# Splitting the copy of the transposed attention probabilities between VectorE and ScalarE in two fused transformer layers

**Profile.** The page is one execution under the profiler, slowest core; times in us unless marked ns, Lnnn a source line. Parts: engine busy times, 40 slices in busy tenths (PEclk is TensorE's granted clock), DMA queues, the critical chain, the costliest instruction groups (busy, mean ns, idle before and its releaser), DMA issues. The chain is left out here.

```text
span 5731.4 us, 65583 instructions
## 1 busy us (share of the span) xinstructions
PE 4783.9 (83%) x21952; PEld 3192.2 (56%) x21952; DVE 3975.5 (69%) x6438; ACT 3146.1 (55%) x5768; POOL 2193.9 (38%) x1157
## 2 busy tenths in 40 slices
PE   5898986999677777777579999999958999989996
PEld 3666664777422222222256666667646666666664
DVE  6888884332488888888577777777737777777773
ACT  4545553444455656556356566556635656656654
POOL 0222121332366767667323333333322433333433
PEclk8999998999798999999799999999979999999998
DMA  1000001000000000000100000000010000000000
GB/s 50 26 29 29 29 23 72 19 0 0 14 8 15 11 15 15 12 14 15 58 4 16 16 12 12 16 12 12 12 40 4 19 20 20 16 23 20 16 19 23
DMA packets 32823, 112.38 MB, mean 20 GB/s; under 512 B 4816, under 2 KB 5776, under 8 KB 32144
## 3 DMA queue, kind: packets, MB, share of 16 engines
q1 hardware_dynamic: 32528, 108.71, 5.1%
HBM read 66.75 MB, written 41.94 MB: 19 GB/s over the span
## 5 line engine op out<-in xcount | busy, mean ns | idle before, releaser
L1241 POOL TENSOR_TENSOR mb_h<-mb_h,mb_crow 128x1024 f32<-128x1024 f32 x256 | 670.7, 2622 | 386.9 <-DVE mb_h L1181 386.9
L1810 DVE CUSTOM_DVE_ANT_0 tr_work<-tr_ps,tr_mask 128x256 f32<-128x256 f32 (+1 forms) x1024 | 337.8, 386 | 512.2 <-issue 511.8
L1671 ACT ACTIVATE tr_work<-tr_work,tr_nmax 128x256 f32<-128x256 f32 (+1 forms) x1024 | 480.7, 471 | 347.4 <-DVE tr_nmax L1810 345.9
L2008 POOL TENSOR_TENSOR tr_work<-tr_work 128x512 f32<-128x512 f32 x256 | 327.9, 1303 | 723.8 <-DVE tr_work L1839 723.8
L1181 DVE TENSOR_TENSOR_SCAN mb_h<-mb_abar,mb_ps 128x1024 f32<-128x1024 f32 x256 | 585.3, 2286 | 15.4 <-issue 2.8
L954 PE MATMUL mb_ps<-mb_h,mb_ident 128*128 128x512 f32 x1024 | 549.8, 665 | 0.8 <-POOL mb_h L1241 0.8
L565 POOL TENSOR_TENSOR rw_k2l<-rw_k2f,rw_k2h 128x1024 fp32r<-128x1024 f32 x64 | 168.3, 2630 | 735.9 <-ACT rw_k2h L354 735.9
L942 PE MATMUL mb_ps<-mb_rows,mb_pick 96*128 96x512 bf16 x512 | 162.6, 401 | 322.9 <-DVE mb_ps L1174 316.4
L1951 POOL TENSOR_TENSOR tr_hidl<-tr_work,tr_hidh 128x512 fp32r<-128x512 f32 x192 | 246.2, 1296 | 433.9 <-ACT tr_hidh L1700 429.2
L1470 PE MATMUL tr_ps<-tr_ident,tr_work 128*128 128x128 f32 x1792 | 254.9, 284 | 117.4 <-DVE tr_work L1904 117.0
L1904 DVE TENSOR_SCALAR tr_work<-tr_work,tr_rinv 128x256 f32<-128x256 f32 (+1 forms) x1024 | 338.3, 394 | 9.0
(11 more groups left out here) (283 smaller groups left out, 12268.0 us busy)
## 6 DMA issues: line engine op xcount, KB each, us to landing
rw_xin<-x_dram SPq DMA_DIRECT2D x16, 512.0 KB, 3.4
rw_xo<-x_dram SPq DMA_DIRECT2D x16, 512.0 KB, 3.5
x_rw<-rw_xo SPq DMA_DIRECT2D x16, 512.0 KB, 2.6
X<-x_rw SPq DMA_DIRECT2D x16, 512.0 KB, 3.2
x_mid<-X SPq DMA_DIRECT2D x16, 512.0 KB, 2.7
z_mid<-mb_z SPq DMA_DIRECT2D x16, 512.0 KB, 2.6
tr_zin<-z_mid SPq DMA_DIRECT2D x16, 512.0 KB, 3.3
z_next<-tr_zf SPq DMA_DIRECT2D x16, 512.0 KB, 3.1
```

The source lines that it names most:

```text
L1241: nc.gpsimd.tensor_tensor(hst[st % DEEP][:], hst[st % DEEP][:], crow[st % ROWS][:].unsqueeze(1).broadcast_to([P, CH, T]), ALU.mult).then_i ...
L1671: last = nc.scalar.activation(prob[:, n, first:], prob[:, n, first:], ACT.Exp, scale=-1.0, bias=nmax[:, n:n + 1], accum_out=rsum[:, n:n + 1])
L1810: nc.vector.tensor_tensor_reduce(prob[:, n, first:], both_banks[:, n, first:], mask[:, first:], -1.0, 3.0e38, ALU.add, ALU.min, nmax[:, n: ...
L2008: last = nc.gpsimd.tensor_tensor(dst[:, :, e], dst[:, :, e], src[:, :, 1 - e], ALU.add)
```

**Timings so far.**

| | value |
|---|---|
| median of three runs | 5735.9 us |
| the profiled execution, its own time | 5733.31 us |
| its span in the profile | 5731.4 us |
| mean granted TensorE clock over the span | 0.946 of full |
| PE, DVE, ACT, POOL busy, share of the span | 83%, 69%, 55%, 38% |
| first transformer layer, 2850 to 4240 us: PE, DVE, ACT busy | 1226.95, 964.64, 814.23 us of 1390 |
| second transformer layer, 4240 to 5640 us: PE, DVE, ACT busy | 1227.49, 992.89, 834.36 us of 1400 |

**Reference program.**

```python
# 16 sequences of 512 tokens, 256 channels; HEADS = 8, DIM_HEAD = 64, WINDOW = 128, DEPTH = 2
def local_attention(q, k, v):
    ...                                   # every window sees itself and the window before it
    sim = jnp.einsum('bhwid,bhwjd->bhwij', bq, bk)
    sim = jnp.where(mask, -jnp.finfo(sim.dtype).max, sim)
    attn = jax.nn.softmax(sim, axis=-1)
    out = jnp.einsum('bhwij,bhwjd->bhwid', attn, bv)

def _layer(x, wqkv, qs, ksc, wo, lg, lb, w1, b1, w2, b2):
    h = shift_token(x)
    q, k, v = jnp.split(h @ wqkv, 3, axis=-1)
    q = l2norm(q) * qs
    k = l2norm(k) * ksc
    q, k = rotary_xpos(q, k)
    x = x + local_attention(q, k, v) @ wo
    h = shift_token(x)
    h = (h - mu) / jnp.sqrt(var + 1e-05) * lg + lb
    h = h @ w1 + b1
    a, g = jnp.split(h, 2, axis=-1)
    return x + (a * jax.nn.gelu(g, approximate=False)) @ w2 + b2
```

**Modification.** The copy of the transposed probabilities is divided by score bank: VectorE copies the first bank (entries 0 and 1 of `tprob`), ScalarE the second (entries 2 and 3). A new semaphore `tprob1` counts ScalarE's half, and TensorE waits for both halves before the next scores and before the products with V. On ScalarE the half copy stands last in a tick, except at `d == 4` and `d == 6`: there it stands behind the copies of the gates and in front of the gelu.

```diff
-        names = ("qk v sq ssq ssm rln rn sin cos add rot tr tcopy vcopy scores nmax probs rinv pn turned tprob o "
+        names = ("qk v sq ssq ssm rln rn sin cos add rot tr tcopy vcopy scores nmax probs rinv pn turned tprob tprob1 o "
...
@@ TensorE, scores
                 wait(pe, G["tprob"], nth(i, TICKS, rel, g - 1))
+                wait(pe, G["tprob1"], nth(i, TICKS, rel, g - 1))
@@ TensorE, attend
                 pe.wait_ge(G["tprob"], nth(i, TICKS, rel, g))
+                pe.wait_ge(G["tprob1"], nth(i, TICKS, rel, g))
@@ ScalarE
+            def upper_turned(i, rel, g):
+                first = 0 if g // 2 else WIN
+                act.wait_ge(G["turned"], nth(i, TICKS, rel, g))
+                nc.scalar.activation(tprob[:, 2:4, first:], both_banks[:, 2:4, first:], ACT.Copy).then_inc(G["tprob1"], 1)
...
                     gate_copy(i, rel, "g0")
                     gate_copy(i, rel, "g1")
                     gate_copy(i, rel, "g2")
+                if d == 4 and live(rs):
+                    upper_turned(i, rs, gs)
+                if d == 4 and live(rel):
                     gelu(i, rel, 2, "g2")
...
                     gate_copy(i, rel, "g3")
                     gate_copy(i, rel, "g4")
                     gate_copy(i, rel, "x5")
+                if d == 6 and live(rs):
+                    upper_turned(i, rs, gs)
+                if d == 6 and live(rel):
                     gelu(i, rel, 5, "x5")
                 if d == 7 and live(rel):
                     high_hidden(i, rel, "a2")
                     high_hidden(i, rel, "x5")
+                if d not in (4, 6) and live(rs):
+                    upper_turned(i, rs, gs)
@@ VectorE
-                    nc.vector.tensor_copy(tprob[:, :, first:], both_banks[:, :, first:]).then_inc(G["tprob"], 1)
+                    nc.vector.tensor_copy(tprob[:, 0:2, first:], both_banks[:, 0:2, first:]).then_inc(G["tprob"], 1)
```

**Outcome.** The kernel now needs 1.2% more time.

The change makes the kernel slower: 5803.11 us (5800.77 to 5804.4) against 5735.43 us, a ratio of 1.0118 with a 95% interval of 1.0106 to 1.0131, or 68 us more. The profiled execution of the kernel after took 5803.07 us, with a span of 5801.3 us. The prediction had said slower, 5768 us, in a range up to 5795: the direction holds, the size is twice what it said, and the time lies outside the range.

A forecast was written before the change was run, and what follows sets the result against it. No engine is full in the transformer layers; a loop of dependent steps across engines sets each tick's length. Minus 0.53 plus 2 times 0.8 us, over 32 sequence passes, adds 35 us: 5768 us, range 5738 to 5795.

The forecast's parts named there:

- The gain at d = 2: Tick d = 2, where TensorE waits for VectorE's copy: shortening it from 1.22 to 0.69 us gains 0.53 us.
- No gain in the other ticks: Odd ticks and d = 0: other TensorE work covers the copy; d = 4, 6: ScalarE holds the next tick; gain nothing.
- The delay of the gelu: At d = 4 and 6 ScalarE's half copy precedes the gelu, which starts about 0.8 us later, as does work behind it.
- The sum for the delay: Each of 32 sequence passes: minus 0.53 plus 2 times 0.8, plus 1.1 us, or 35 us in all.
- a longer wait of TensorE costs only its own length: Behind the gelu, exponentials through projections start about 0.8 us later; the rest is untouched, with no term for TensorE's clock.

**Why the prediction was right in direction and wrong in size.**

The change divided a copy between VectorE and ScalarE; it ran 68 us slower (1.0118, 1.0106 to 1.0131), where 32 us slower than 5736 had been predicted. A sequence passes through each layer in eight ticks, d = 0 to 7; ScalarE runs the gelu at the end of d = 4 and d = 6, with the half copy of these ticks in front of it. **The main cause is ScalarE's half copy in front of the gelu, in two ticks of eight.** With the copy divided only in those two ticks the kernel took 5819 us, 82 us more than before; with it divided in the six others alone it took 5729 us, 8 us less than before. About half of the loss is the delay of the gelu itself, and about half is a fall of TensorE's clock behind the waits that the delay lengthens.

**The gain at d = 2: right.** The prediction took 0.53 us from the tick where TensorE waits for VectorE's copy. The copy went from 1.22 to 0.68 us, and the median tick from 10.39 to 9.81 us.

**No gain in the other ticks: right, with a detail.** The prediction counted nothing there, since other work covers the copy, or since the next tick is held by ScalarE. d = 0 became 0.17 us shorter and d = 1 as much longer. At d = 4 the tick did shrink, from 9.73 to 9.15 us in the first layer, but the tick behind it was held by ScalarE and took it back: with TensorE's clock up it was 12.2 us long, 1.36 more than the 10.84 of before, which is the 0.58 and about 0.8 of delay.

**The delay of the gelu: right.** It was put at 0.8 us, for a wait for the transposes and a copy of 0.60 us. The trace has 0.80 us between the last gate copy and the table load, and 0.01 us before the change; the tick d = 7 became 0.84 us longer where the clock stayed up. TensorE's wait for the scaled probabilities grew by 54 us over both layers, near 2 times 0.8 times 32, or 51 us, but in part by luck: at d = 5 of the first layer it grew by 1.27 us in most sequences, as TensorE began its scores earlier, and by little in four of 13. In the Trainium skill, "ScalarE: Activation LUTs", under "What ACT_TABLE_LOAD costs", a table load is put at about 1283 ns, the same for every set of functions. The loads here take 1.28 us before and after. From the start of the first load to the end of the second the gelu's block took 4.17 us in both traces, so it moved and didn't grow.

**The sum for the delay: nearly right.** Minus 0.53 and plus 2 times 0.8, 32 times, came to 35 us. With TensorE's gaps filled by transposes whose result nobody reads, in both kernels, so that the clock stays up, the kernel after and the kernel before are 32 us apart (5754.2 and 5721.8), and their median ticks differ by 1.05 us a sequence in the first layer and 0.57 in the second, 26 us in all. In the second layer d = 5 shows only 0.33 us of the delay at the full clock (12.98 to 13.31 us). A wait of TensorE for GpSimd in the same tick, in front of the variance of the last layer norm, shrank from 25.6 to 13.7 us in all, which may be where the rest of the delay went; this wasn't tested.

**The step that failed: that a longer wait of TensorE costs only its own length.** The prediction said that behind the gelu everything starts 0.8 us later, and that the rest of the kernel is untouched; its sum had no term for TensorE's clock. The gap in front of the transposes grew from 1.07 to 1.93 us at d = 7 and, in the first layer, from 1.02 to 2.29 us at d = 5 in most sequences. Behind the longer gap the granted clock fell from 2.4 to 1.2 GHz in 17 of 24 ticks d = 7: behind the transposes of one of them its mean was 0.59 of full, and four pairs of matmuls took 1.06 to 1.10 us that had taken 0.62 to 0.71. Such a tick was 14.1 us long, beside 12.6 us with the same delay at the full clock and 11.7 us before. The fall costs about 1.5 us, nearly twice the delay that brings it on. When TensorE was given twelve transposes whose result nobody reads in each of these gaps, the delay stayed and the time went from 5803 to 5754 us. Six of them in each gap took 15 us off the kernel before, so by these times about 35 of the 68 us are the clock's and 32 the delay's. The split isn't sharp: by the ratios it is 30 and 38, by the median ticks 42 and 26.

In the Trainium skill, "TensorE: Matmul & The Clock Gate", the section "HAM oscillation — how this bites in real kernels" tells of a loop in which TensorE waits for a DMA between bursts of matmuls; the wait brings the clock down again in each turn, so that each burst starts slow. The traces here agree in part: the slow matmuls stand right behind a wait of 1.9 to 2.3 us, here for VectorE, but in 17 of 24 ticks d = 7 and not in every one.

What stays open: why the kernel with the copy divided only outside the gelu's ticks gained 8 us and not the 18 that were expected. Its trace, of the slowest of its ten runs, has a smaller gain at d = 2 (0.43 us) and six ticks d = 7 of 24 with a fallen clock, three before, but neither was isolated. A half copy behind the gelu instead of in front of it wasn't tried either, and no run separates the wait for the transposes (0.19 us in the trace) from the copy (0.60 us).

**What to carry to other kernels.**

Before work is put on an engine that idles, look at what stands behind it in that engine's order: 0.6 us in front of a block that the next tick waits for is a loss even where the engine is idle half of the time, and here the same half copy was worth 8 us with those two places left out. Where a change lengthens a gap of TensorE, read the granted clock of the stretch behind it and give it a term of its own in the sum. To tell a delay from the clock that it brings down, fill the gap with matmuls whose result nobody reads, in the kernel after and in the kernel before: what the fill gives back is the clock's part. Look also at what the fill costs where there is no gap; here it was 1.3 us in the first eight ticks of a layer.

**What was not expected of the hardware.**

- Short gaps were enough. The clock fell behind waits of 1.93 us at d = 7 and of 2.3 to 2.4 us at d = 5 of the first layer, though not every time: of nine such ticks d = 5 seven had the fall (13.8 us long, beside 12.2), and with the same delay 7 of 24 ticks d = 7 took 12.5 to 12.6 us and 17 took 13.9 to 14.2 us. In 12 of 13 sequences of the first layer exactly one of the ticks d = 5 and d = 7 had the fall. At d = 5 of the second layer a wait of 1.50 us for the scaled probabilities and one of 0.86 us for GpSimd, 1.1 us apart, had it as well in one tick of 15.0 us. In the kernel before, waits of 1.1 us at d = 7 had it in three of 24.
- Transposes of the identity, twelve in 1.47 us, kept the granted clock of the tick at 1.00. TensorE's added work made the kernel after faster by 49 us; six in each gap made the kernel before faster by 15 us.
